# Attention kernel: probability-times-value products issued two key units at a time, with values read in place

## The edit

The order takes the scores of units k+2 and k+3 ahead of the values of units k and k+1, and issues the values of these two directly after each other. Eight probability tiles (two to a unit) take the place of four, in the whole of `work`. The projection writes the values with their bias into a tensor of their own, 17 columns to a head with a one in the last, and the products read it there: their stationary operand has 17 columns and not 32, and they write 17 partitions of each head's 32. The copies into `v_stage` and their semaphore are gone. VectorE reads numerators and sum at other places of the transposed bank.

```diff
--- before
+++ after
@@ -119,6 +119,7 @@
 NBLK = NG * NB
 ROWS_NS = 8500
 OUT_NS = 2000
+SWITCH_NS = 200
 
 
 def schedule():
@@ -137,10 +138,10 @@
             return step_end[n - 1] + 400
         return step_end[n - 3] if n >= 3 else 0.0
 
-    segments = [("scores", 0, 0), ("scores", 0, 1)]
-    for k in range(NG * NU):
-        segments += [("scores", k + 1, 0), ("scores", k + 1, 1)] if k + 1 < NG * NU else []
-        segments.append(("values", k))
+    segments = [("scores", k, hh) for k in range(2) for hh in range(2)]
+    for k in range(0, NG * NU, 2):
+        segments += [("scores", m, hh) for m in (k + 2, k + 3) if m < NG * NU for hh in range(2)]
+        segments.append(("values", k + 1))
     for seg in segments:
         k = seg[1]
         b, j, w = UNITS[k % NU]
@@ -152,7 +153,7 @@
                 if j == 0:
                     ready = max(ready, rows_at[blk]) if len(rows_at) > blk else None
             else:
-                ready = max(exp_end[k, 1], out_free if j == 0 else 0.0)
+                ready = max(exp_end[k, 1], out_free if j == 1 else 0.0)
             n = len(step_end)
             a = step_ready(n) if n < NSTEP else None
             if a is not None and (a <= pe or ready is None or a < ready):
@@ -172,8 +173,8 @@
             act = max(act, pe + 150) + 2 * w * 0.83 + 80
             exp_end[k, seg[2]] = act + 100
         else:
-            pe += 4 * w * 0.46
-            pv_end.append(pe)
+            pe += 4 * (w + UNITS[(k - 1) % NU][2]) * 0.42 + SWITCH_NS
+            pv_end += [pe, pe]
             if j == TPB * (b + 1) - 1:
                 dve = max(dve, pe + 150) + OUT_NS
                 out_free = dve - OUT_NS + 800
@@ -215,7 +216,7 @@
 ACC_ORDER = [("out", p) for p in range(NT // 2)] + [("down", p) for p in range(NT // 2)]
 EARLY_OUTS = NT // 2 - 2
 TAIL_UNIT = NG * NU - TPB * NB + 2
-assert all(e[0] != "step" for e in SCHEDULE[SCHEDULE.index(("values", TAIL_UNIT)):])
+assert all(e[0] != "step" for e in SCHEDULE[SCHEDULE.index(("values", TAIL_UNIT + 1)):])
 
 
 TR_AFTER = (0, 2)
@@ -257,10 +258,9 @@
         yT = xT
         q_stack = sb("q_stack", [P, 2, NB, G, TB], BF16)
         k_stack = sb("k_stack", [P, 2, G, T], BF16)
-        v_stage = sb("v_stage", [P, 2, NT, G, HD, 2])
+        v_all = sb("v_all", [P, NT, H, HD + 1])
         work = sb("work", [P, 8192])
-        v_all = work[:, 0:NT * D].rearrange("p (i c) -> p i c", i=NT)
-        probs = work[:, 4096:8192].rearrange("p (s k c) -> p s k c", s=4, k=2)
+        probs = work[:, 0:8192].rearrange("p (s k c) -> p s k c", s=8, k=2)
         qk_f = work[:, 4096:5120].rearrange("p (s c) -> p s c", s=2)
         qk_p = work[:, 5120:8192].bitcast(BF16).rearrange("p (s r c) -> p s r c", s=4, r=3)
         hidden = work[:, 0:MMAX * TB].rearrange("p (m c) -> p m c", m=MMAX)
@@ -366,7 +366,6 @@
         at_first = sems("at_first", 2)
         at_rest = sems("at_rest", 2)
         at_stack = sems("at_stack", 2)
-        at_vst = sems("at_vst", 2)
         at_score = sems("at_score", 2)
         at_exp = sems("at_exp", 2)
         at_pv = sems("at_pv", 2)
@@ -603,7 +602,7 @@
                 if b == 1:
                     pool.iota(iota8[:, :, :], pattern=[[0, TPB], [1, E1]], base=0, channel_multiplier=0,
                               allow_small_or_imprecise_dtypes=True).then_inc(const_pool, 1)
-                    pool.memset(v_stage[:, :, :, :, :, :], 1.0).then_inc(const_pool, 1)
+                    pool.memset(v_all[:, :, :, HD:HD + 1], 1.0).then_inc(const_pool, 1)
                 elif b == 2:
                     pool.iota(iota_g, pattern=[[1, G0], [0, I0]], base=0, channel_multiplier=0,
                               allow_small_or_imprecise_dtypes=True).then_inc(const_pool, 1)
@@ -618,10 +617,6 @@
                 pool.wait_ge(after, value)
                 xv = xs[:, b * TPB:(b + 1) * TPB, :]
                 pool.tensor_tensor(xv, xv, brow[:, row:row + 1, :].broadcast_to([P, TPB, D]), ALU.add).then_inc(xb_done[n], 1)
-
-            def stage_v(l, grp):
-                pool.tensor_copy(v_stage[:, grp % 2, :, :, :, 0],
-                                 v_all[:, :, grp * G * HD:(grp + 1) * G * HD].rearrange("p i (h d) -> p i h d", d=HD)).then_inc(at_vst[l], 1)
 
             def split_max(l, n):
 
@@ -654,20 +649,10 @@
                         pool.wait_ge(pj_parts[0], 4 * (b + 1))
                         later_constants(b)
                         pool.wait_ge(const_pool, CONST_POOL_1 + (1, 3, 5, 6)[b])
-                pool.wait_ge(pj_v[l], NT)
-                stage_v(l, 0)
                 for what, n in SIDE_ORDER:
-                    if what == "output":
-                        grp = n // NB + 2
-                        if n % NB == NB - 1 and grp < NG:
-
-                            pool.wait_ge(at_pv[l], (grp - 1) * NU)
-                            stage_v(l, grp)
-                    elif A_STEPS[n % NA][0] == "row":
+                    if what == "step" and A_STEPS[n % NA][0] == "row":
                         split_max(l, n)
-                        if n // NA == 0 and A_STEPS[n][1] == 1:
-                            stage_v(l, 1)
-                        elif n // NA == 0 and A_STEPS[n][1] == NB - 1:
+                        if n // NA == 0 and A_STEPS[n][1] == NB - 1:
                             for b in range(NB):
                                 add_row(l, 2 * l + 1, b, ln_xn[2 * l], TPB * (b + 1))
                 if l == 1:
@@ -727,9 +712,9 @@
                     w = UNITS[k % NU][2]
                     for hh in range(2):
                         act.wait_ge(at_score[l], 2 * k + hh + 1)
-                        if hh == 0 and k >= 2:
-                            act.wait_ge(at_pv[l], k - 1)
-                        act.activation(probs[:, (2 * k + hh) % 4, :, 0:w], psum[:, 2 * hh:2 * hh + 2, 0:w], ACT.Exp).then_inc(at_exp[l], 1)
+                        if hh == 0 and k >= 4:
+                            act.wait_ge(at_pv[l], k - 3)
+                        act.activation(probs[:, (2 * k + hh) % 8, :, 0:w], psum[:, 2 * hh:2 * hh + 2, 0:w], ACT.Exp).then_inc(at_exp[l], 1)
 
                 def hidden_rows(b):
                     if l == 0:
@@ -882,12 +867,10 @@
                 if j == 0:
                     if blk:
                         pe.wait_ge(at_ofree[l], blk)
-                    if b == 0:
-                        pe.wait_ge(at_vst[l], grp + 1)
                 pe.wait_ge(at_exp[l], 2 * k + 2)
                 for h in range(G):
-                    last = pe.matmul(psum[32 * h:32 * h + 32, O_BANK, TB - w:TB], v_stage[:, grp % 2, j, h, :, :].rearrange("p d a -> p (d a)"),
-                                     probs[:, (2 * k + h // 2) % 4, h % 2, 0:w], start=(j == 0), stop=(j == TPB * (b + 1) - 1),
+                    last = pe.matmul(psum[32 * h:32 * h + HD + 1, O_BANK, TB - w:TB], v_all[:, j, G * grp + h, :],
+                                     probs[:, (2 * k + h // 2) % 8, h % 2, 0:w], start=(j == 0), stop=(j == TPB * (b + 1) - 1),
                                      skip_group_check=True)
                 last.then_inc(at_pv[l], 1)
 
@@ -1007,10 +990,11 @@
                     elif event[0] == "scores":
                         scores(l, event[1], event[2])
                     else:
+                        values(l, event[1] - 1)
                         values(l, event[1])
-                        pair = event[1] - TAIL_UNIT
-                        if 0 <= pair < EARLY_OUTS:
-                            out_pair(l, pair)
+                        for pair in (event[1] - 1 - TAIL_UNIT, event[1] - TAIL_UNIT):
+                            if 0 <= pair < EARLY_OUTS:
+                                out_pair(l, pair)
 
                 transpose_rows(2 * l + 1, 0)
                 pe.wait_ge(at_exp[l], 2 * NG * NU)
@@ -1119,8 +1103,8 @@
                         for step in early_steps(i // 2 - 1):
                             step_max(l, step)
                     dve.wait_ge(pj_mm[l], 4 * NB + i // 2 + 1)
-                    V.tensor_tensor(v_all[:, i, :], psum[:, HID_BANKS[i // 2 % 4], i % 2 * D:(i % 2 + 1) * D], brow[:, 2 * l, :],
-                                    ALU.add).then_inc(pj_v[l], 1)
+                    V.tensor_tensor(v_all[:, i, :, 0:HD], psum[:, HID_BANKS[i // 2 % 4], i % 2 * D:(i % 2 + 1) * D].rearrange("p (h d) -> p h d", d=HD),
+                                    brow[:, 2 * l, :].rearrange("p (h d) -> p h d", d=HD), ALU.add).then_inc(pj_v[l], 1)
 
             def step_max(l, n):
 
@@ -1148,11 +1132,11 @@
                 dve.wait_ge(at_pv[l], grp * NU + sum(1 for v in UNITS if v[0] <= b))
                 V.transpose(o_t, psum[:, O_BANK, :]).then_inc(at_ofree[l], 1)
                 dve.wait_ge(at_ofree[l], blk + 1)
-                ov = o_t.rearrange("p (k d a) -> p k d a", d=HD, a=2)
+                ov = o_t.rearrange("p (k c) -> p k c", c=32)
                 nv = o_n[:, :].rearrange("p (k d a) -> p k d a", d=HD, a=2)
```

(4 more changed lines are left out.)

## The computation

```python
q = x @ Wq + bq          # x: layer-normed, [2048, 256]; 16 heads of 16 numbers
k = x @ Wk + bk
v = x @ Wv + bv
scores = einsum('bhtd,bhsd->bhts', q, k) * scale
probs = softmax(scores + causal, axis=-1)
y = einsum('bhts,bhsd->bhtd', probs, v)
x = x + y.transpose(0, 2, 1, 3).reshape(B, T, 256) @ Wo + bo
x = x + mixture_of_experts(layernorm(x))
```

## Where the time went without the edit

| | us |
|---|---|
| device time, median of 3 | 1514.62 (1504.64 to 1517.55) |
| span of the profiled execution | 1506.2 |
| TensorE busy | 1374.2 (91%) |
| VectorE busy | 1014.5 (67%) |
| ScalarE busy | 683.9 (45%) |
| GpSimd busy | 171.6 (11%) |
| products with the values (L889) on TensorE | 300.3 |
| scores of pass B (L872) on TensorE | 347.5 |
| scores of pass A (L857) on TensorE | 394.9 |
| exponentials (L732) on ScalarE | 542.0 |
| maxima of pass A (L1132) on VectorE | 679.3 |

### Its profile

The page is one execution under the profiler, slowest core; times in us unless marked ns, Lnnn a source line. Parts: engine busy times, 40 slices in busy tenths (PEclk is TensorE's granted clock), DMA queues, the critical chain, the costliest instruction groups (busy, mean ns, idle before and its releaser), DMA issues.

```text
span 1506.2 us, 20133 instructions
## 1 busy us (share of the span) xinstructions
PE 1374.2 (91%) x7816; PEld 624.4 (41%) x7816; DVE 1014.5 (67%) x2035; ACT 683.9 (45%) x853; POOL 171.6 (11%) x231
## 2 busy tenths in 40 slices
PE   3757999999999998999985899999999999899998
PEld 2432333333333343665543333333333334365565
DVE  7666988988988814445375798898898881424221
ACT  2403446665666664212250344566666566523211
POOL 5510030011010000000041003001101000100000
PEclk9987999999999998999998799999999999899999
DMA  4595200800800000000059620080080000000000
GB/s 129 165 122 62 58 14 1 98 8 5 97 5 5 8 5 4 29 1 1 0 152 132 67 75 5 1 94 12 2 101 5 5 8 5 5 0 15 15 14 14
DMA packets 55487, 58.10 MB, mean 39 GB/s; under 512 B 13110, under 2 KB 49886, under 8 KB 55344
## 3 DMA queue, kind: packets, MB, share of 16 engines
q1 hardware_dynamic: 55392, 56.81, 23.1%
HBM read 37.02 MB, written 15.18 MB: 35 GB/s over the span
## 4 chain that ended last, share of the span: by engine, by line
PE 77%; DVE 12%; DMA 6%; ACT 2%; SPq 1%; issue 1%; POOL 1%; DVEq 0%; ACTq 0%; POOLq 0%
PE psum L889 17%; PE psum L857 15%; PE psum L872 15%; PE psum L982 8%; PE psum L960 6%; DVE mx L1132 5%; PE psum L968 5%; DMA k_stack<-k_parts 2%; PE psum L907 2%; PE psum L875 2%; PE psum L860 2%; DMA q_stack<-area 2%; PE psum L920 1%; PE psum L812 1%; DVE area L1149 1%
## 5 line engine op out<-in xcount | busy, mean ns | idle before, releaser
L732 ACT ACTIVATE work<-psum 128x1024 f32<-128x1024 f32 (+3 forms) x640 | 542.0, 893 | 457.2 <-PE psum L872 249.5
L1132 DVE TENSOR_REDUCE mx<-psum 128x1 f32<-128x512 f32 (+3 forms) x1120 | 679.3, 668 | 96.4 <-PE psum L857 56.7
L857 PE MATMUL psum<-k_stack,q_stack 108*128 108x512 bf16 (+3 forms) x1280 | 394.9, 364 | 35.2 <-DMA k_stack<-k_parts 24.9
L872 PE MATMUL psum<-q_stack,k_stack 111*128 111x512 bf16 (+3 forms) x1280 | 347.5, 353 | 14.3 <-DMA q_stack<-area 12.8
L889 PE MATMUL psum<-work,v_stage 128*32 128x512 f32 (+3 forms) x2560 | 300.3, 541 | 6.9 <-DVE area L1149 6.0
L857 PEld LDWEIGHTS psum<-k_stack,q_stack 108*128 108x128 bf16 x1280 | 116.1, 99 | 315.7 <-DVE mx L1132 234.2
L872 PEld LDWEIGHTS psum<-q_stack,k_stack 111*128 111x128 bf16 x1280 | 118.1, 99 | 159.6 <-ACT work L732 61.6
L982 PE MATMUL psum<-w_mix,work 128*128 128x256 f32 x512 | 123.2, 400 | 0.9 <-DVE work L1275 0.9
L1171 DVE TENSOR_TENSOR xs<-psum,xs 128x512 f32<-128x512 f32 x32 | 22.1, 691 | 134.1 <-PE psum L982 85.7
L982 PEld LDWEIGHTS psum<-w_mix,work 128*128 128x128 f32 x512 | 101.0, 201 | 21.3 <-issue 5.8
L860 PE MATMUL psum<-tri,ident_bf 128*128 128x128 bf16 x512 | 102.9, 227 | 0.0
(11 more groups left out here) (120 smaller groups left out, 866.9 us busy)
## 6 DMA issues: line engine op xcount, KB each, us to landing
q_stack<-q_parts SPq DMA_DIRECT2D x36, 256.0 KB
k_stack<-k_parts SPq DMA_DIRECT2D x36, 256.0 KB
q_parts<-work SPq DMA_DIRECT2D x32, 192.0 KB, 2.8
k_parts<-work SPq DMA_DIRECT2D x16, 384.0 KB, 3.0
xT<-area SPq DMA_DIRECT2D x32, 128.0 KB, 2.6
q_stack<-q_parts SPq DMA_DIRECT2D x12, 192.0 KB, 10.7
k_stack<-k_parts SPq DMA_DIRECT2D x12, 192.0 KB, 11.8
xs<-x SPq DMA_DIRECT2D x4, 512.0 KB, 5.5
```

The source lines that it names most:

```text
L732: act.activation(probs[:, (2 * k + hh) % 4, :, 0:w], psum[:, 2 * hh:2 * hh + 2, 0:w], ACT.Exp).then_inc(at_exp[l], 1)
L857: last = pe.matmul(dst, q_stack[0:KA, par, i // TPB, h0 + h, i % TPB * P:(i % TPB + 1) * P], k_stack[0:KA, par, h0 + h, s0:s0 + w], start= ...
L872: last = pe.matmul(psum[:, h, 0:w], k_stack[0:KB, grp % 2, h, j * P:(j + 1) * P], q_stack[0:KB, grp % 2, b, h, TB - w:TB], start=True, sto ...
L1132: V.tensor_reduce(mx[:, h0:h0 + nh, i, s0 // TB], slot[:, 0:nh * w].rearrange("p (h c) -> p h c", h=nh), AX.X, ALU.max).then_inc(a_max[l], 1)
```

## Forecast, written ahead of the run

The prediction took TensorE to bound the attention. From 1514.6 us it took off 34 for turns and 6 for the output bank and added 12 for VectorE, giving about 1487 us, with a range of 1466 to 1510 us.

## Timing with the edit

The kernel now needs 8.9% more time.

The changed kernel takes 1647.14 us as the median of four runs (1643.81 to 1651.14), the kernel before 1514.84 us on the same chip: a ratio of 1.0895, with a 95% interval of 1.0857 to 1.0933. That is 132 us more. The profiled execution has a span of 1649.1 us.

What follows compares the result with a forecast made beforehand.

Steps and rivals of the forecast that it cites:

- the sum: The forecast time for the whole kernel: 1514.6 - 34 - 6 + 12, about 1487 us.
- TensorE bounds the attention: In the attention, TensorE was taken as the limit: busy for 148.10 of 150 us between 300 and 450 us.
- The turn between wide scores and narrow products: On TensorE, going between score matmuls and value products: 0.09 us at entry plus 0.12 us, an estimated 0.21 us a turn.
- The turns saved: On TensorE, pairs save one turn in two, 160 over both layers: 34 us.
- The wait for the output bank: TensorE's wait, 3.0 us in the first layer, should go as scores of two units stand between: 6 us for two layers.
- the hidden copies and the 17 columns change nothing: Copies on GpSimd were hidden, and 17 columns instead of 32 save nothing, since 512 moving columns set the matmul length.
- 12 us back for VectorE's idling at a pair: At each pair VectorE, 87% busy, idles longer with partly drained banks; 12 us of the saving was taken back.
- The strongest way to the other side: VectorE starves a further 0.5 us at roughly 120 pairs, 60 us, giving about 1535 us; slower by over 1% had chance 0.09.

## Review

### Why the prediction was wrong

Forecast were 1487 us; measured were 1647 us. The main cause of the slowdown is one that the sum didn't have at all, a change in the order of the DMA queue, and this is the first step that failed: TensorE's waits for rows of maxima (the negated maxima of a query block, sent by DMA into the query operand), which the sum silently left as they were. The queue follows TensorE's order of work. With the new order, the row of maxima that the third query block of the next group needs stands behind the 18 transfers of a later group's stack, twice a layer. One such row was ready at 274.28 us, its issue began at 283.59, and its last piece landed 22.88 us after the start of its own issue, where the median is 1.8; TensorE stood still for 17.42 us. Its wait for such rows went from 12.8 to 83.6 us over the kernel. With only these transfers put behind the row, that wait was 15.5 us and the changed kernel took 1572.5 us: 75 of the 132 us.

The second cause is the pairing itself, the value products of two units issued directly after each other. In the order of steps of the kernel before, with values in place, 17 columns and eight probability tiles, the kernel took 1508.1 us; with nothing new but that the products of an even unit move to just ahead of those of the odd one, it took 1561.2 us: 53 us. The new order of steps, with the row sent first, lies 11 us above that (1572.5 less 1561.2), and values in place with 17 columns take about 4 off (a ratio of 0.9971 to the kernel before). 75 + 53 + 11 - 4 is 135 by construction, as these are the steps of one chain of kernels; it differs from the 132 measured because the kernel before took 1512.3 us beside these runs and 1514.84 beside the changed kernel. The cause of the 11 us is not isolated. The trace shows TensorE waiting 19.9 us for VectorE's negated maxima, in 18 waits, where the pairs in the old order of steps have 7.8 us in 10.

Point by point:

- That TensorE bounds the attention was right. It was busy for 148.10 of 150 us, so a wait put into it is paid nearly in full.
- The turn between wide scores and narrow products was sized well. Unpaired, a unit of 512 columns holds TensorE for 1.00 us in the kernel before and for 0.98 with values in place; a pair holds it for 1.84 us (the next matmul starts at 334.37 after 332.53), and one entry of 0.09 us goes. That is 0.12 + 0.09 = 0.21 us a pair, as forecast, and 0.04 more for values in place. TensorE's busy time in the products fell from 300.3 to 265.8 us, 34.5 where 34 were forecast; here the match is in part luck, as 3.8 of it came with values in place and without any pair.
- The turns saved don't show in the time, nor even in TensorE's busy time as a whole: 1374.3 us unpaired and 1374.0 us in pairs. An estimate of what took it back: a scores matmul lasts 0.38 us where the next can start after 0.22, so a matmul with a wait behind it counts 0.16 us more. The pairs have 231 waits for VectorE's maxima and ScalarE where the unpaired kernel has 46, and 185 times 0.16 us is 30 us.
- The wait for the output bank went, 6 us, as forecast. That the hidden copies and the 17 columns change nothing was nearly right: without the pairs, the rest of the change gave 4 us.
- The second step that failed is the one that gave 12 us back for VectorE's idling at a pair. By the forecast's own terms the pairs had to bring 34 + 6 - 12 = 28 us; they cost 53, so that what is given back is 53 + 40 = 93 us and not 12. VectorE's share was too small: TensorE's waits for its maxima rose from 9.5 to 29.2 us. ScalarE was left out entirely: its score banks hold one unit, and TensorE waited 33.6 us for it in all, where the unpaired kernel has 1.3. ScalarE's average, 63% busy, doesn't show this. The sum took the other engines' slack as an average, while in the pairs two units of scores follow each other too closely for ScalarE, and then nobody gets new work for 1.84 us.
- The strongest way to the other side, which came to 1535 us, was placed rightly in starving engines, but named VectorE alone and not the queue. What a reader could have seen ahead is in the kernel: the loop that places rows, outputs and stacks in the DMA queue follows the schedule, so a new schedule is a new queue order. The kernel's own `schedule()` also returns TensorE's end for a layer, 407.2 us with the old code and 461.3 with the new. It has no queue in it (a row always takes 8.5 us) and overstates the pairs, with 108 us for two layers where the kernel with the row of maxima sent first lost 60, but its sign was right.

Which part of the pair costs the time is open in part. With half of the columns in the products, a pair holds TensorE about as long as one full unit did, and pairs cost 26 us and not 53 (1431.4 us single, 1457.0 in pairs). But TensorE's new waits for ScalarE and VectorE were as long as with full columns (34.1 and 29.8 us), and the halving also brought VectorE nearer to being the limit (busy for 94% of a stretch where it had 88%). So the waits hang little on the length of the pair. That two units of scores in a row bring them is read from the timeline, and how much the length costs besides isn't shown. A kernel with the products as late as in the pairs, but single, took 1544.7 us; 27 of its 37 us are a wait for the output bank that the pairs don't have.

With the row sent first the waits for rows fell by 68 us and the time by 75. The clock is the likely part of the other 7; no run takes it alone. Around the first hole of the changed kernel (280 to 330 us; the columns are length, busy time of TensorE, weight loads, VectorE, ScalarE and GpSimd, granted clock, DMA share and GB/s) the granted clock goes from 1.00 (2.4 GHz) to 0.50 (1.2 GHz), and TensorE comes back to full clock only after 314 us, though it works again from 309.9 us on:

```profile
280.00:292.00 12.00, 11.87 (x99) 5.15 (x92) 8.71 (x15) 5.31 (x8) 0.00 (x0) 1.00 1.05 97
292.00:310.00 18.00, 0.58 (x7) 0.34 (x6) 1.73 (x3) 0.00 (x0) 0.00 (x0) 0.59 0.73 79
310.00:314.00 4.00, 4.00 (x10) 1.39 (x11) 1.98 (x3) 2.08 (x3) 0.00 (x0) 0.50 0.00 0
314.00:320.00 6.00, 5.22 (x32) 1.60 (x30) 4.38 (x8) 4.25 (x5) 0.00 (x0) 0.84 0.01 1
320.00:330.00 10.00, 9.99 (x63) 3.11 (x62) 8.11 (x15) 5.53 (x7) 0.00 (x0) 1.00 0.04 15
```

The Trainium skill, "TensorE: Matmul & The Clock Gate", section "What's actually happening", lists two states of the clock, 1.2 GHz when idle and 2.4 GHz when busy. The trace agrees with that: 0.50 behind 17.4 us of idling, 1.00 in the busy stretches.

### What to carry to other kernels

When the order of work on the busiest engine changes, print the order that every other queue takes from it, the DMA queue above all: a small transfer that somebody waits for must not come to stand behind a large one that is needed later. Grouping like work on one engine also pushes the other work together, and saves its turns only if the engines around it can store a whole group's worth of both; compare each with the work that their banks hold, for each neighbour by itself, however low its average is.

### What the runs showed of the hardware

A piece of 4 KB of a row of maxima lands 1.8 us after the start of its issue in the median; behind a stack of 12 transfers of 256 KB and 6 of 32 KB one took 22.88 us. The issues themselves were held up too: single issues of the stack that otherwise take about 0.45 us took 1.90 and 4.51 us near its end. The kernel before has this as well, with 2.30 and 3.37 us at the end of the same stack; there TensorE doesn't wait for what comes next. The Trainium skill, "DMA: Bandwidth & Descriptors", section "Queues, rings and completion order", says that descriptors are consumed in ring order on each DMA engine. The trace agrees, with that row landing only at 309.9 us, 26 us after the stack's last transfer was sent.

Weights of 17 columns load in 97 ns and those of 32 in 109 ns (medians), while the matmuls have a median of 592 ns with both. With 17 columns the eight matmuls of a unit still run side by side, 0.98 us from the first start to the next scores.
